# Side work of VectorE moved behind the units product, slots learnt in two passes, experts chosen lot by lot, late weight pieces loaded from the first step of the shared stage

## What was changed

It has seven parts.

- In the steps of MoE_0, VectorE does the looks, the splits of raw weights and the low parts of MoE_0's weights after the units product of the step; before, they stood ahead of it. ScalarE writes the high part of the rows at the end of the step.
- Before MoE_1, the seats come right behind the token column, and the slots are learnt in two passes of matmuls, first the token numbers, then the gates.
- The answers of the first lot are loaded as two halves with a semaphore each.
- Late weight pieces are staged in four slots in place of two, and their loads are issued at steps 0 to 30 (two ahead of the first step) instead of from step 9 on; they are split at other steps.
- In the shared stage the logits are copied and the two best experts picked for each lot of 4 tiles at steps 2, 14, 19 and 21, on the logits themselves; before, for all 16 tiles at step 22, on exponentials.
- The softmax of the gates follows the choice. Slots are found, learnt and read one step earlier, and GpSimd begins its gate products on a signal of its own.
- The steps of the row norms and of the adds of answers are moved by up to two.

```diff
@@ -72,8 +72,14 @@
 FREE_P, FREE_Q = 0, 4
 STAGES = 4
 STAGED = EARLY - 2 * HALVES
-STAGED_LATE = LATE - 2 * HALVES
+STAGED_LATE = LATE - HALVES
 LATE_BLOCKS = (0, 1, 2, 3, 5, 4)
+LATE_AT = (0, 2, 7, 8, 14, 15, 16, 19, 20, 21, 30, 31)
+LATE_LOADS = {0: (2, 3), 3: (4,), 5: (5,), 9: (6,), 10: (7,), 18: (8,), 21: (9,), 24: (10,), 30: (11,)}
+NORM_STEPS = {0: (1, (0, 1)), 1: (1, (2, 3)), 5: (2, (0, 1)), 6: (2, (2, 3)), 12: (3, (0, 1)), 13: (3, (2, 3))}
+LOGIT_STEPS = (0, 9, 14, 21)
+CHOICE_STEPS = (2, 14, 19, 21)
+LATE_SLOT = (0, 1, 2, 3, 0, 1, 2, 3, 2, 3)
...
         def late_stage(q):
             if q < STAGED_LATE:
-                o = 2 * NE * BLOCK - BLOCK + (q % 2) * CHUNK
+                slot = LATE_SLOT[q]
+                o = 2 * NE * BLOCK - (1 if slot < 2 else 2) * BLOCK + (slot % 2) * CHUNK
                 return R[:, o:o + CHUNK]
             return raw[:, 1 if q < LATE - 1 else 0]
...
+        def late_round(q):
+
+            return LATE_SLOT[:q + 1].count(LATE_SLOT[q])
...
-        learnt_flat = ps[:, 3, 0:PARTS * SLOT_TILES]
+        learnt_of = [(ps[:, a, 0:SLOT_TILES], ps[:, b, o:o + 2 * SLOT_TILES].rearrange("p (v q) -> p v q", v=2))
+                                       for a, b, o in ((2, 7, 0), (3, 3, SLOT_TILES))]
...
         def late_pieces(m):
-            if 11 <= m < 27 and m % 2:
-                return ((m - 11) // 2,)
-            return {27: (8,), 28: (9,), 30: (10,), 31: (11,)}.get(m, ())
+            return tuple(q for q, step in enumerate(LATE_AT) if step == m)
...
@@ -512,13 +522,15 @@
                 block, b = divmod(q, HALVES)
                 source = w2_half[:, 0, b] if block == 0 else w1_half[:, FREE_Q + LATE_BLOCKS[block] - 2, b]
                 if q >= STAGED_LATE:
-                    if STAGED_LATE < q < LATE - 1:
-                        sp.wait_ge(late_low, q)
+                    if q == LATE - 1:
+                        sp.wait_ge(learnt_ok[1], 1)
                     sp.dma_start(late_stage(q), source).then_inc(late_last[q == LATE - 1], 16)
                 else:
-                    if q >= 2:
-                        sp.wait_ge(late_low, q - 1)
-                    sp.dma_start(late_stage(q), source).then_inc(late_in[q % 2], 16)
+                    if late_round(q) > 1:
+                        sp.wait_ge(late_low, max(p for p in range(q) if LATE_SLOT[p] == LATE_SLOT[q]) + 1)
+                    elif LATE_SLOT[q] >= 2:
+                        sp.wait_ge(x3_ok, 2)
+                    sp.dma_start(late_stage(q), source).then_inc(late_in[LATE_SLOT[q]], 16)
...
@@ -527,29 +539,25 @@
             for b, landed in enumerate(scattered):
                 sp.wait_ge(landed, 16 * ((SLOT_TILES - b + Y_RING - 1) // Y_RING))
-            for k in range(TOP1):
-                sp.dma_start(y_stage[:, k], y_d[k * TOKENS:k * TOKENS + WIDE].rearrange("(t p) c -> p t c", p=P)).then_inc(y_in[0], 16)
+            for half, landed in enumerate((y_in[0], y_second)):
+                for k in range(TOP1):
+                    lo = k * TOKENS + half * 2 * P
+                    sp.dma_start(y_stage[:, k, 2 * half:2 * half + 2], y_d[lo:lo + 2 * P].rearrange("(t p) c -> p t c", p=P)).then_inc(landed, 16)
             def out_store(g):
                 sp.wait_ge(x4_ok, 2 * (g + 1))
                 sp.dma_start(out_d[g * WIDE:(g + 1) * WIDE].rearrange("(t p) c -> p t c", p=P), X[:, g * LOT:(g + 1) * LOT, :]).then_inc(out_stored, 16)
+            for q in range(2):
+                late_load(q)
             for t in range(LOT):
                 rows_store(1, t)
             for m in range(SHARED_STEPS):
                 t = row_tile(m - 1)
                 if t is not None:
                     rows_store(1, t)
-                if m == 9:
-                    sp.wait_ge(x3_ok, 2 * LOTS)
-                for q in late_pieces(m + 2):
-                    if q < STAGED_LATE:
-                        late_load(q)
-                if m in (25, 28, 29):
-                    late_load(STAGED_LATE + (25, 28, 29).index(m))
-                if m == 30:
-                    sp.wait_ge(learnt_ok[1], 1)
-                    late_load(LATE - 1)
+                for q in LATE_LOADS.get(m, ()):
+                    late_load(q)
                 if m % HCD == 3 and m > HCD:
                     out_store(m // HCD - 1)
             out_store(LOTS - 1)
...
             wide_q = (P, CHOICES, SLOT_TILES)
             pool.tensor_tensor(learn[:, :, 0], learn[:, :, 2], token_no[:].unsqueeze(2).broadcast_to(wide_q), ALU.mult)
+            pool.wait_ge(learn_hot, 2)
             pool.tensor_tensor(learn[:, :, 1], learn[:, :, 2], gate2[:, 0].unsqueeze(2).broadcast_to(wide_q), ALU.mult).then_inc(learn_hot, 1)
-            pool.wait_ge(learn_hot, 2)
+            pool.wait_ge(learn_hot, 3)
             pool.tensor_tensor(learn[:, :, 2], learn[:, :, 2], gate2[:, 1].unsqueeze(2).broadcast_to(wide_q), ALU.mult).then_inc(learn_hot, 1)
...
@@ -826,8 +835,6 @@
                     t = n + LATER + 1
                     act.wait_ge(normed_ok[0], 1)
                     rows_of(0, t)
-                if LOT <= n + LATER < TILES:
-                    rows_hi(0, n + LATER)
                 if n + SPLIT_AHEAD < UNITS0:
                     weights_hi(n + SPLIT_AHEAD)
                 if g >= 0 and off in (7, 10, 13, 16):
@@ -844,6 +851,8 @@
                 if 0 <= n - UNITS0 - GLU_SPLITS < GLU_PIECES:
                     glu_hi(n - UNITS0 - GLU_SPLITS)
                 units_hi0(n)
+                if LOT <= n + LATER < TILES:
+                    rows_hi(0, n + LATER)
...
@@ -890,7 +899,7 @@
                     act.wait_ge(stage_last[q % 2], 16 * ((q - STAGED) // 2 + 1))
                 block = q // HALVES
                 if block == 6:
-                    act.wait_ge(learnt_ok[0], 1)
+                    act.wait_ge(learnt_ok[0], 2)
...
@@ -927,14 +936,9 @@
             def late_hi(q):
                 if q < STAGED_LATE:
-                    act.wait_ge(late_in[q % 2], 16 * (q // 2 + 1))
+                    act.wait_ge(late_in[LATE_SLOT[q]], 16 * late_round(q))
                 else:
-                    act.wait_ge(late_low, STAGED_LATE)
-                    if q == LATE - 1:
-                        act.wait_ge(late_last[1], 16)
-                    else:
-                        act.wait_ge(late_last[0], 16 * (q - STAGED_LATE + 1))
-                if q == LATE - HALVES:
+                    act.wait_ge(late_last[q == LATE - 1], 16)
                     act.wait_ge(learnt_ok[1], 1)
                 first = q >= HALVES
                 nc.scalar.activation(late_target(q, 0), late_stage(q), ACT.Copy, scale=scale[:, 0, 0:1] if first else scale[:, 0, 1:2]).then_inc(late_high, 1)
...
@@ -964,6 +968,7 @@
                     shared_home(t)
                 if m == 22:
                     act.wait_ge(top_d[1], 1)
+                    nc.scalar.activation(den[:], den[:], ACT.Exp, scale=1 / TOKEN_SCALE)
                     nc.scalar.activation(ex1[:], ex1[:], ACT.Exp, scale=1 / TOKEN_SCALE).then_inc(top_e[1], 1)
                 for q in late_pieces(m):
                     late_hi(q)
...
@@ -1273,6 +1278,14 @@
                 k = n - UNITS0
                 if 0 <= k < GLU_PIECES:
                     raw_look(k, LOOKS + k)
+                if 0 <= k - GLU_SPLITS - 1 < GLU_PIECES:
+                    glu_lo(k - GLU_SPLITS - 1)
+                if 0 <= k - WIDE_LOOKS < LOOKS:
+                    raw_look(2 * GLU_PIECES + k - WIDE_LOOKS, k - WIDE_LOOKS)
+
+            def scale_side(n):
+
+                k = n - UNITS0
                 if k == GLU_PIECES:
                     dve.wait_ge(raw_done, GLU_PIECES)
                     nc.vector.tensor_reduce(peak[:, 0:1], peaks[:, LOOKS:LOOKS + W13_PIECES], AX.X, ALU.max)
@@ -1281,10 +1294,6 @@
                     widen(2, 4, 2, peaks_T[0:2])
                 if k == SCALES1 + 2:
                     glu_scales(2, 4, pow2_1, scale1, unscale1, float(C * C), scales1_ok)
-                if 0 <= k - GLU_SPLITS - 1 < GLU_PIECES:
-                    glu_lo(k - GLU_SPLITS - 1)
-                if 0 <= k - WIDE_LOOKS < LOOKS:
-                    raw_look(2 * GLU_PIECES + k - WIDE_LOOKS, k - WIDE_LOOKS)
                 if k == WIDE_LOOKS + LOOKS:
                     dve.wait_ge(raw_done, 2 * GLU_PIECES + LOOKS)
                     dve.wait_ge(bias_peak, 1)
@@ -1328,6 +1337,19 @@
                 link(nc.vector.tensor_copy(ex1[:, lo:hi], ps[:, bank, 0:LOT * E1].rearrange("p (t e) -> p t e", e=E1)))
                 pick_two(lo, hi, ex1)
                 nc.vector.tensor_tensor(used[:, lo:hi], hot_all[:, 0, lo:hi], hot_all[:, 1, lo:hi], ALU.add).then_inc(used_ok[0], 1)
+
+            def logits2_home(g):
+
+                lo, hi = g * LOT, (g + 1) * LOT
+                dve.wait_ge(n_lg, 2 * TILES + hi)
+                link(nc.vector.tensor_copy(ex1[:, lo:hi], ps[:, 3, lo * E1:hi * E1].rearrange("p (t e) -> p t e", e=E1)))
+                dve.sem_inc(lg_home, 1)
+
```

(135 more changed lines are left out.)

## The computation

```
x = x + relu(conv_w @ concat(ln(x), 25 window similarities) + conv_b)
t = tokens(x)
t = t + MoE_0(ln(t))      # 16 experts, 192 units, top 8 by softmax; silu(x Wg) * (x Wu), then Wd; dense
x = x + MoE_1(ln(x))      # 8 experts, 256 units, top 2; gelu(x w1) * (x w3), then w2
t = t + MoE_2(ln(t))      # 8 experts, 1024 units, top 2, plus one shared expert;
                          #   gelu(x W1 + b1), then W2 + b2, gates not renormalized, SCALE
```

## Where the time went without the edit

| | |
|---|---|
| measured, median of 3 | 1155.92 us (1155.26 to 1158.65) |
| profiled execution, its own time | 1157.12 us |
| its span in the trace | 1155.4 us |
| TensorE busy | 969.1 us, 84% |
| VectorE busy | 665.3 us, 58% |
| ScalarE busy | 460.0 us, 40% |
| GpSimd busy | 367.6 us, 32% |
| mean granted TensorE clock | 0.914 of full speed |

### One profiled run, no edit

The page is one execution under the profiler, slowest core; times in us unless marked ns, Lnnn a source line. Parts: engine busy times, 40 slices in busy tenths (PEclk is TensorE's granted clock), DMA queues, the critical chain, the costliest instruction groups (busy, mean ns, idle before and its releaser), DMA issues.

```text
span 1155.4 us, 19906 instructions
## 1 busy us (share of the span) xinstructions
PE 969.1 (84%) x6829; PEld 618.8 (54%) x6829; DVE 665.3 (58%) x1322; ACT 460.0 (40%) x688; POOL 367.6 (32%) x335
## 2 busy tenths in 40 slices
PE   3796587899999899999538887399758999999995
PEld 3553254555555466556325554267435777777774
DVE  6566466658668867775666766376763333333332
ACT  1312454532454333243317765368532333333331
POOL 5700132232332233233126775200131343333332
PEclk9655699999999999999859999599879999999998
DMA  8400311145545676572214663815121222222221
GB/s 272 154 0 1 62 50 47 47 141 169 168 138 165 174 222 197 167 221 69 67 57 150 219 216 106 164 51 151 55 90 39 37 37 42 43 38 38 37 38 19
DMA packets 65596, 120.09 MB, mean 104 GB/s; under 512 B 10163, under 2 KB 35944, under 8 KB 65507
## 3 DMA queue, kind: packets, MB, share of 16 engines
q1 hardware_dynamic: 51107, 95.25, 27.5%
q0 software_dynamic: 14400, 23.60, 9.8%
HBM read 101.91 MB, written 16.91 MB: 103 GB/s over the span
## 4 chain that ended last, share of the span: by engine, by line
PE 43%; issue 29%; POOL 11%; DVE 9%; DMA 4%; ACT 2%; DVEq 0%; SPq 0%; POOLq 0%; ACTq 0%
POOL h L640 11%; PE ps L1674 10%; PE ps L1675 9%; PE ps L1676 9%; PE ps L1669 4%; PE ps L1737 2%; PE ps L2103 2%; PE ps L1967 2%; DVE R L1450 1%; PE ps L1738 1%; PE ps L2056 1%; PE ps L2058 1%; PE ps L2057 1%; DMA out_tokens<-ybuf,token 1%; DVE R L1555 1%
## 5 line engine op out<-in xcount | busy, mean ns | idle before, releaser
L640 POOL TENSOR_TENSOR h<-h,R 128x512 f32<-128x512 f32 x96 | 128.2, 1336 | 374.4 <-ACT h L788 298.3
L1674 PE MATMUL ps<-R 128*128 128x512 f16 (+1 forms) x448 | 155.6, 360 | 23.5 <-DVE h L1251 14.3
L1675 PE MATMUL ps<-R 128*128 128x512 f16 (+1 forms) x448 | 155.8, 360 | 0.0
L1676 PE MATMUL ps<-R 128*128 128x512 f16 (+1 forms) x448 | 155.7, 360 | 0.0
L794 ACT ACTIVATE hT<-h 128x512 f16<-128x512 f32 x96 | 60.3, 628 | 196.9 <-DVE h L1251 190.5
L978 ACT ACTIVATE h<-ps,unscale 128x1024 f32<-128x1024 f32 x39 | 43.5, 1115 | 183.4 <-PE ps L1676 183.4
L691 POOL DMA_INDIRECT out_tokens<-ybuf,token x39 | 61.8, 1586 | 165.7 <-DVE ybuf L1649 159.1
L1255 DVE TENSOR_TENSOR hT<-h,hT 128x512 f16<-128x512 f32 x96 | 66.5, 692 | 78.4 <-ACT hT L794 78.4
L1674 PE MATMUL ps<-R,hT 128*128 x390 | 106.4, 273 | 2.8 <-DVE h L1506 1.1
L1862 PE MATMUL ps<-R,hT 128*128 128x256 f16 x384 | 104.7, 273 | 2.5 <-DVE hT L1255 2.5
L1675 PE MATMUL ps<-R,hT 128*128 x390 | 106.3, 273 | 0.0
(11 more groups left out here) (327 smaller groups left out, 2043.6 us busy)
## 6 DMA issues: line engine op xcount, KB each, us to landing
R<-weights_by_expert SPq DMA_DIRECT2D x192, 128.0 KB, 3.5
spare<-in_w SPq DMA_DIRECT2D x44, 512.0 KB, 4.3
R<-in_w SPq DMA_DIRECT2D x44, 512.0 KB, 4.1
R<-in_wgu SPq DMA_DIRECT2D x32, 192.0 KB, 6.1
R<-in_wd SPq DMA_DIRECT2D x8, 384.0 KB, 6.4
X<-answers_by_choice POOLq DMA_DIRECT2D x6, 512.0 KB, 8.4
X<-in_x SPq DMA_DIRECT2D x4, 512.0 KB, 5.7
R<-in_w2c SPq DMA_DIRECT2D x4, 512.0 KB, 4.5
```

Source lines behind the costliest of these rows:

```text
L640: pool.tensor_tensor(s_gate[:, b], s_gate[:, b], combs[:, n % RING], ALU.mult).then_inc(m_comb, 1)
L1674: nc.tensor.matmul(out, a_hi, w_hi, start=start, stop=False)
L1675: nc.tensor.matmul(out, a_hi, w_lo, start=False, stop=False)
L1676: return nc.tensor.matmul(out, a_lo, w_hi, start=False, stop=stop)
```

## Measured

Faster: a run takes 3.2% less time than it did.

The changed kernel takes 1119.9 us (1118.3 to 1121.1), against 1156.3 us for the kernel before on the same chip: ratio 0.9682, 95% interval 0.9662 to 0.9701, that is 36 us or 3.2% faster. The range of the forecast ended at 1122 us. The profiled execution has a span of 1116.6 us.

A forecast was written before the change was run, and what follows sets the result against it. The prediction took TensorE to set the pace nearly everywhere, with wins only where it stands still. It summed 6 + 3.5 - 1 + 14 = 22.5 us off 1155.92, giving 1133.5 us, between 1122 and 1146 us.

The forecast's parts named there:

- the first term: Units stage of layer 0: moving VectorE's side work behind TensorE's waits there saves 6 us.
- the 23 us: Units stage of layer 0: TensorE waits 14.5 us for rows carried home and 8.5 us for the units product.
- The other three terms: Learning the slots 3.5 us saved, entry to the shared stage 1 us lost, its last eleven steps 14 us saved.
- Slots learnt in two passes: Before the third layer's experts: two gate products and short gate arithmetic go behind the token pass, saving 3 to 4 us.
- Entry to the shared stage: Split load may save 1 us, but two 512 KB weight pieces sit ahead of the row stores: 1 us loss.
- The feared three delays of 6 us: Strongest way to the other side: early pieces delay three row stores 6 us each; about 1160 us; slower given 0.03.
- Tail of the shared stage: Last eleven steps of the shared stage: choice, load waits and fewer remainders together save 14 us.
- its parts, 3, 7.4 and 3 us: Shared stage's last eleven steps: savings from lot-by-lot choice, two load waits gone, and four fewer remainders on VectorE.
- The choice: Shared stage's end: choosing experts lot by lot leaves a quarter in the tail, saving about 3 of 4.5 us.
- the two load waits on the chain: Shared stage's end: waits of 3.69 and 3.75 us for two late weight pieces, 7.4 us, go wholly.
- The wait for GpSimd, which was to stay: Shared stage's end: TensorE's 6.5 us for the GpSimd product largely stays, since its three products keep their order.

## Review

### Why the forecast had the right side and too small a size

**The main cause.** In the layer with 16 experts, VectorE's side work (remainders of weights, looks for the largest magnitude, splits of raw weights) was moved from ahead of the units product to right behind it. With this order put back alone, and everything else of the change kept, the kernel took 1144.5 us against 1119.9: 24.6 of the 36 us. That includes ScalarE's part of the order (its high rows behind its high units), which put back alone cost 4.4 us. The stage from the first to the last units product shrank from 425.2 to 399.5 us, and to 425.3 us with the order put back.

**The mechanism: the work now fills a wait that VectorE had in every step.** VectorE multiplies the units, ScalarE writes their high part, and only then can VectorE write the low part. One step of the kernel before on VectorE (start, length, instruction, and in brackets the idle time before it): the look (L1260) stands ahead of the product (L1251), and before the low part (L1255) there are 0.69 us of nothing. In this step the look delays nothing, as the product waits for GpSimd after it. Of the 93 products from 146 to 563 us, 48 waited so; nearly all the others began when VectorE's own work ahead of them was done.

```profile
300.40 1.21 DVE L1260 TENSOR_REDUCE peaks<-R 128x1 f32<-128x1024 f32 x1
302.45 0.69 DVE L1251 TENSOR_TENSOR h<-ps,h 128x512 f32<-128x512 f32 x1 [0.84 <-POOL h L640]
303.84 0.69 DVE L1255 TENSOR_TENSOR hT<-h,hT 128x512 f16<-128x512 f32 x1 [0.69 <-ACT hT L794]
```

The same in the changed kernel: product (L1256), look (L1265) and low part (L1260) follow each other.

```profile
285.63 0.69 DVE L1256 TENSOR_TENSOR h<-ps,h 128x512 f32<-128x512 f32 x1 [1.74 <-POOL h L648]
286.24 1.21 DVE L1265 TENSOR_REDUCE peaks<-R 128x1 f32<-128x1024 f32 x1
287.37 0.68 DVE L1260 TENSOR_TENSOR hT<-h,hT 128x512 f16<-128x512 f32 x1
```

Over the stage VectorE's wait for ScalarE before the low part fell from 76.3 to 11.9 us, and its wait for GpSimd rose from 44.7 to 106.4 us: VectorE is now early at the product and waits there, and TensorE, which stood 8.5 us for the product before, has no such wait from 140 us on. Four more kernels bear on it. With looks and splits alone moved it took 1142.8 us, with the weight remainders alone 1146.5 us. With all of it moved one place further, behind the low part, it took 1153.3 us: VectorE's wait for ScalarE was open again (73.8 us) and TensorE stood 18.6 us for weight remainders in 100 us, though each took its short 1.01 us. And with the work straight ahead of the product, but behind GpSimd's product of the same step, it took 1159.3 us: the wait for ScalarE was 65.9 us, and TensorE stood 19.0 us for the product.

**The step of the forecast that failed** is the first term: "they still have to be done by the same VectorE, so I count on a quarter to a third of the 23 us: 6 us". The term measured 24.6 us. The reason given was wrong: that the work stays with VectorE does not mean that it only moves the waiting, as VectorE was not full there. It was busy 289 of the stage's 417 us (146 to 563 us) and idled 76.3 us in a gap of its own making, between two of its instructions. The forecast read TensorE's waits and not VectorE's, where that gap is the largest row. All three of TensorE's waits on work that stood behind the moved work (14.5 us for one layer's rows, 8.5 us for the product, 3.0 us for the next layer's rows) went, and the wait for remainders rose from 1.7 to 6.9 us. The 3.0 us had also been left out of the sum. ScalarE's part of the reorder was not priced at all; put back alone it cost 4.4 us. The other three terms were too large together: 16.5 us forecast, and 11 us left when the order alone is put back. Had they been right and the first as it was, the total would have been further off.

**Slots learnt in two passes:** 3 to 4 us forecast by taking the two gate products (1.47 us each) off the path; 2.9 us found from the last units product to the first MoE_1 answer (49.1 to 46.2 us). The size was right, the reason only in part. The token numbers no longer wait for the gates, but the gate products are still on the chain: TensorE waits 4.6 us for them before its second pass, and the first tile's work stands behind that pass.

**Entry to the shared stage:** a loss of 1 us forecast, since two weight pieces of 512 KB would hold up the row stores. From the last MoE_1 answer to the first shared step it took 1.3 us more, so the size was right, but by luck. The store on the chain took 5.32 us against 5.97 before, and TensorE stood 5.3 us for these rows against 5.5. What grew on the chain is the load of the first answers, now in four transfers with the two pieces right behind them: 7.29 us against 5.01; beginning with the first half alone gave back 2.7 us. Which of the two made the load longer was not tested. The feared three delays of 6 us did not come.

**Tail of the shared stage:** 14 us forecast (its parts, 3, 7.4 and 3 us, add up to 13.4). From the last lot but one's sums (802.8 us before, 773.9 us after) to the first MoE_2 tile it went from 79.9 to 70.7 us, 9.2 us, of which 1.1 us was lost earlier in the stage. The choice gave 2.4 of its 4.5 us. Of the two load waits on the chain, 7.4 us, one of 4.0 us stayed, at another piece; with that piece split two steps later the trace was 2.7 us shorter, though the times don't resolve it. The wait for GpSimd, which was to stay, went (6.5 us to none). TensorE's waits in this tail fell by less than these parts: from 23.5 us (803 to 885 us) to 16.9 us (774 to 847 us), with those for the shared units' low part at 7.1 us against 5.5. What did not shrink is VectorE's own slow work while GpSimd multiplies, worked out below; how the remaining shortfall divides was not tested.

### What to carry to other kernels

Before pricing work that is moved within an in-order engine, list that engine's own waits: a pair of instructions with another engine's work between them (here product, ScalarE's copy, low part) leaves a gap in each step that side work can fill: here 26.0 us of TensorE's waits went and 5.2 us came. The neighbouring places are not equivalent: right behind the first of the pair the kernel took 1119.9 us, ahead of it 1144.5 us, behind the second 1153.3 us. A wait that TensorE shows for one small copy may really be for whatever stands ahead of that copy on its engine: 14.5 us of waits for a copy of 0.4 us fell to 1.8 us when the weight remainders alone were moved from ahead of it.

### What the runs showed of the hardware

Where VectorE's weight remainders and splits, which read two operands from SBUF, ran together with GpSimd's product, they took about twice as long: up to 2.09 us for a remainder against 1.01, and 2.37 us for a split against 1.28. The 24 weight remainders, from the groups of VectorE between 110 and 260 us, of the kernel before:

```profile
L1222 DVE SCALAR_TENSOR_TENSOR R<-R,pow 128x768 f16<-128x768 f32 x24 | 35.1, 1470 | 0.1
```

and of the changed kernel:

```profile
L1227 DVE SCALAR_TENSOR_TENSOR R<-R,pow 128x768 f16<-128x768 f32 x24 | 24.0, 1009 | 0.0
```

The splits went from 22.9 to 15.3 us in all, while a look, which reads one operand, took 1.21 us in either place. The Trainium skill, "SBUF — State Buffer", section "Who interferes with whom", says that a VectorE instruction with two SBUF inputs contends with a GpSimd instruction that reads SBUF, and that a reduction never does; both agree with these numbers. The surprise is that taking away these 18.7 us of busy time brings nothing by itself: with the same work ahead of the product but behind GpSimd's, the remainders took 24.2 us and the kernel 1159.3 us. A likely reading, not tested by itself: while GpSimd is multiplying, VectorE has its product still to wait for, so a stretched instruction partly stands in for that wait. How much of the gain at the right place is due to the shorter instructions stays open; with the twelve splits alone moved the kernel took 1149.9 us, about 6 us less, more than their share by number.

The same stretching stays in the shared stage of the changed kernel, on VectorE from 799 to 815 us, while GpSimd's three products run (801.15 to 809.2 us):

```profile
801.59 1.87 DVE L1637 TENSOR_SCALAR gate<-gate 128x16 f32<-128x16 f32 x1
...
804.26 2.82 DVE L1579 SCALAR_TENSOR_TENSOR hT<-hT,pow 128x512 f16<-128x512 f32 x1
807.00 4.43 DVE L1473 TENSOR_TENSOR R<-seat_no,slot_pf 128x1024 f16<-128x1024 f16 x2
811.36 0.74 DVE L1579 SCALAR_TENSOR_TENSOR hT<-hT,pow 128x512 f16<-128x512 f32 x1
812.02 2.35 DVE L1473 TENSOR_TENSOR R<-seat_no,slot_pf 128x1024 f16<-128x1024 f16 x2
```

A multiplication of 16 elements per partition took 1.87 us, the low part 2.82 us and then 0.74 us, and a pair of seats 4.43 and then 2.35 us. Worked out from these, with 0.2 us for the small multiplication, as the small ones behind it take (0.17 to 0.19 us), that is 1.7 + 2.1 + 2.1 = 5.9 us of VectorE's time in the tail. In the kernel before a split took 3.22 us on the chain against 1.21 us, and a pair of seats 6.44 against 2.27 us: 6.2 us.
